# Paired 64-row products, row maxima first on VectorE, and transfers issued by GpSimd, in an attention and scan kernel

**Profiler page.** One profiled execution on the slowest core, in us unless ns is written; L12 is line 12 of the kernel. 1 busy time (PEld: TensorE's weight loads), 2 busy tenths in 40 slices (PEclk: granted clock), 3 DMA queues, 4 the chain that ended last, 5 costly groups with the idle time before them and its releaser, 6 DMA issues.

```text
span 128.1 us, 4775 instructions; the slowest of 8 cores (127.1 to 128.1 us)
## 1 busy us (share of the span) xinstructions
PE 119.6 (93%) x2033; PEld 82.0 (64%) x1862; DVE 93.9 (73%) x403; ACT 89.8 (70%) x168; POOL 44.9 (35%) x84
## 2 busy tenths in 40 slices
PE   2999898999999999699889999999999999999991
PEld 0334453775867859597357777777777777777760
DVE  5888888377998989828676767677766666677662
ACT  4007897899999769973079697795959689595500
POOL 6931969307803156743051013130211313031200
PEclk9999999999999999999999999999999999999999
DMA  3999502211121111100000001001010100101101
GB/s 110 209 271 328 201 26 60 73 36 31 36 56 35 42 50 37 46 0 5 0 0 8 0 0 47 0 5 42 5 42 5 45 3 5 42 5 42 47 0 42
DMA packets 5545, 6.53 MB, mean 51 GB/s; under 512 B 1138, under 2 KB 3892, under 8 KB 5524
## 3 DMA queue, kind: packets, MB, share of 16 engines
q1 hardware_dynamic: 5332, 6.04, 16.2%
q0 software_dynamic: 192, 0.20, 0.6%
HBM read 3.57 MB, written 1.08 MB: 36 GB/s over the span
## 4 chain that ended last, share of the span: by engine, by line
PE 76%; DVE 6%; DMA 5%; ACT 5%; issue 3%; POOL 2%; SPq 1%; DVEq 0%; POOLq 0%; ACTq 0%
PE ps_qk L1056 8%; PE ps_t L1293 7%; PE ps_s L1293 7%; PE ps_s L1026 6%; DMA qq<-qkl 5%; PE ps_v L1014 4%; PE ps_o L1293 4%; PE ps_qk L1293 4%; PE ps_x L1293 4%; PE ps_v L1293 4%; PE ps_o L1014 3%; PE ps_t L1123 2%; POOL qkl L390 2%; PE ps_s L1240 2%; PE ps_t L1110 2%
## 5 line engine op out<-in xcount | busy, mean ns | idle before, releaser
L390 POOL TENSOR_TENSOR qkl<-qk,qq 128x512 f16<-128x512 f32 x8 | 9.4, 1172 | 15.8 <-DVE qq L874 8.0
L1026 PE MATMUL ps_s<-blank 128*128 128x512 f16 x31 | 10.1, 491 | 2.3 <-DVE blank L740 2.3
L1326 PEld LDWEIGHTS <-wsh 128*128 128x128 f16 x127 | 12.2, 96 | 0.0
L1318 PEld LDWEIGHTS <-wsh 128*128 128x128 f16 x127 | 12.1, 96 | 0.0
L891 DVE TENSOR_REDUCE nmax<-ps_s 128x8 bf16<-128x1024 f32 x8 | 9.8, 1219 | 2.3 <-PE ps_s L1082 2.3
L460 POOL TENSOR_TENSOR xrl<-xr,xrh 128x128 f16<-128x128 f32 x7 | 2.9, 419 | 24.1 <-ACT xr L617 24.1
L617 ACT ACTIVATE xlh<-xo,affine 64x128 f16<-64x128 f32 x15 | 9.1, 605 | 1.5 <-DVE affine L735 1.2
L617 ACT ACTIVATE xl<-xo,affine 64x128 f32<-64x128 f32 x14 | 8.5, 605 | 0.2
L557 ACT ACTIVATE gst<-gst,eps 128x1 f32<-128x1 f32 x2 | 0.6, 294 | 11.3 <-DVE gst L711 11.3
L647 ACT ACTIVATE res<-xo,wtb 64x128 f32<-64x128 f32 x16 | 8.2, 515 | 0.3
L1026 PEld LDWEIGHTS ps_s<-blank 128*128 128x128 f16 x31 | 3.7, 125 | 7.5 <-issue 3.8
(11 more groups left out here) (343 smaller groups left out, 511.2 us busy)
## 6 DMA issues: line engine op xcount, KB each, us to landing
raw<-x_taps SPq DMA_DIRECT2D x8, 256.0 KB, 7.9
out<-og SPq DMA_DIRECT2D x8, 132.0 KB, 1.7
xo<-x_rows SPq DMA_DIRECT2D x3, 256.0 KB, 3.0
kk<-kk SPq DMA_DIRECT2D x16, 32.0 KB, 1.9
qq<-qkl SPq DMA_DIRECT2D x16, 32.0 KB, 1.9
kl<-qkl SPq DMA_DIRECT2D x10, 32.0 KB, 1.9
wtb<-w_conv SPq DMA_DIRECT2D x1, 289.0 KB, 6.6
xo<-x_rows SPq DMA_DIRECT2D x2, 128.0 KB, 5.2
```

The source lines that it names most:

```text
L390: nc.gpsimd.tensor_tensor(qkl[s][:], qk[s % 2][:], qq[s][:], ALU.subtract).then_inc(qkl_done, 1)
L1026: nc.tensor.matmul(to, blank[:, 0:P], blank[:], start=True, stop=True)
L1318: nc.tensor.ldweights(wsh[:, 0, :])
L1326: nc.tensor.ldweights(wsh[:, 0, :])
```

**Starting point.**

| what | value |
|---|---|
| time, median of 3 runs (all runs) | 130.19 us (129.96, 130.19, 134.06) |
| profiled execution: its own time | 129.88 us |
| profiled execution: span of the slowest core (all: 127.1 to 128.1) | 128.1 us |
| granted TensorE clock by core | 0.987 to 0.998 |
| busy: PE, DVE, ACT, POOL | 93%, 73%, 70%, 35% of the span |

**Task.**

```python
def _L0_conv_ref(X, Wq, bq, Wk, bk, Wv, bv):      # 3x3 convolutions, dilation 2, 32 channels
    q = _conv_same(X, Wq, bq); k = _conv_same(X, Wk, bk); v = _conv_same(X, Wv, bv)
    scores = jnp.einsum('bhqf,bhkf->bhqk', q, k)  # each image row attends within itself
    attn = jax.nn.softmax(scores, axis=-1)
    return jnp.einsum('bhqk,bhkf->bhqf', attn, v)

def _L1_conv_ref(inputs, w, b):                   # a scan over the 128 columns, from the last
    def step(h, xcol):
        g = jax.nn.relu(conv_col(xcol + h) + b)   # 5 taps along H
        return (g, g)
    ...
x = x + _L0_conv_ref(_gn(x), ...)                 # x: (8, 64, 128, 32) float32
x = x + _L1_conv_ref(_gn(x), ...)
```

**Change tried.** Seven parts. (1) In groups 1 to 5 the low products, and in groups 2 to 6 the scores, run over 64 partitions instead of 32 (`kl` is zeroed at the start, so its other rows add nothing; the scores take the low part of q with them and wait for its transfer too). (2) In groups 1 to 5 the row maximum is added in 16 products of 64 rows and 64 columns, in pairs on different halves, eight before and eight behind the next group's scores, instead of 8 of 128 rows and 128 columns. (3) The transfers of k and of low q of groups 2 to 6 for j = 1 are issued by GpSimd, not SyncE. (4) GpSimd makes the float32 normalised input `xn` of groups 4 to 7, and ScalarE makes the float16 part `xh` of these straight from the raw input. (5) VectorE takes the row maximum first in each step, and changes the order of the rest. (6) `conv_v(1)` stands ahead of `shifted_scores(0)`. (7) At the end, the statistics of group 7 stand ahead of those of group 6, and GpSimd's split of the scan's weights moves from step 1 to step 3.

```diff
 def move(g, s):                                   # SyncE
+    shared = 1 if 2 <= g < NG - 1 else 2
     sp.wait_ge(qq_done, g + 1)
-    for j in range(2):
+    for j in range(shared):
         sp.dma_start(kk[s][q[j]], kk[s][k[j]]).then_inc(k_moved[s], 16)
     sp.wait_ge(qkl_done, g + 1)
-    for j in range(2):
+    for j in range(shared):
         sp.dma_start(qq[s][k[j]], qkl[s][q[j]]).then_inc(ql_moved[s], 16)
...
 def lo_qk(g, s):                                  # GpSimd
     pool.wait_ge(qq_done, g + 1)
+    if 2 <= g < NG - 1:
+        pool.dma_start(kk[s][near], kk[s][far]).then_inc(k_far[g - 2], 16)
     pool.wait_ge(qk_done, g + 1)
     nc.gpsimd.tensor_tensor(qkl[s][:], qk[s % 2][:], qq[s][:], ALU.subtract).then_inc(qkl_done, 1)
+    if 2 <= g < NG - 1:
+        pool.wait_ge(qkl_done, g + 1)
+        pool.dma_start(qq[s][far], qkl[s][near]).then_inc(q_far[g - 2], 16)
...
 def step(g, s, quarter):                          # GpSimd
     if exists(g + 2):
         lo_qk(g + 2, (s + 2) % 4)
-    if g == 1:
+    if g == 0:
+        full_x(4)
+    if exists(g + 5):
+        full_x(g + 5)                             # xn = raw * sc1 + bi1, 128x512 float32
+    if g == 3:
         split_scan_weights()
...
 def step(g, s, quarter):                          # ScalarE
     ...
     if g == 0:
         evac_v(1, 1)
-        normalise(4, 0, 1)
     if exists(g + 4):
         hi(g + 4, s)                              # from raw, not from xn, where g >= 4
-    if exists(g + 5):
-        normalise(g + 5, (s + 5) % 4, quarter + (s + 5) // 4)
...
 def step(g, s, quarter):                          # VectorE
+    row_max(g, s2)
     if g >= 2:
         normed(g - 2, s2)
-    row_max(g, s2)
     if g >= 1:
-        lo_exp(g - 1, 1 - s2, ...)
         lo_v(g, s2)
+        lo_exp(g - 1, 1 - s2, ...)
     ...
-    if exists(g + 3):
-        lo(g + 3, (s + 3) % 4)
     if exists(g + 2):
         copy_hi(g + 2, (s + 2) % 4)
+    if exists(g + 3):
+        lo(g + 3, (s + 3) % 4)
...
-stats2(NG - 2)
 dve.wait_ge(resid_first, 1)
 stats2(NG - 1)
+stats2(NG - 2)
...
 def scores(g, s, quarter):                        # TensorE
-    pe.wait_ge(k_moved[s], quarter * 32 + 32)
+    moved(g, k_moved[s], k_far)
+    wide = 2 <= g < NG - 1
+    if wide:
+        moved(g, ql_moved[s], q_far)
     ...
-    rows = slice(2 * C * j, 2 * C * j + C)
+    rows = slice(2 * C * j, 2 * C * j + (2 * C if wide else C))
...
 def shifted_scores(g, s, quarter, behind_lows=None):
     ...
     k_lows_moved(g, s, quarter)
+    wide = 1 <= g < NG - 2
     for tp in range(TP):
         for j in range(2):
-            rows = slice(2 * C * j, 2 * C * j + C)
+            rows = slice(2 * C * j, 2 * C * j + (2 * C if wide else C))
             nc.tensor.matmul(shifted_bank(g, j)[:, tp, :], kl[s][rows, cols], qq[s][rows, cols], ...)
+    def less_max(j, part, columns):
+        for tp in range(TP):
+            yield nc.tensor.matmul(shifted_bank(g, j)[:, tp, columns],
+                                   nmax[s % 2][part, j, tp:tp + 1].to_broadcast([part.stop - part.start, P]),
+                                   identb[part, columns], ...)
+    def interleaved(swap):                         # j = 0 on one half of the rows, j = 1 on the other, in turn
+        both = [slice(0, P // 2), slice(P // 2, P)]
+        runs = [less_max(j, both[(j + swap) % 2], both[(j + swap) % 2]) for j in range(2)]
+        for pair in zip(*runs):
+            last = pair[1]
+        return last
+    if wide:
+        pe.wait_ge(max_done, g + 1)
+        interleaved(0).then_inc(near_halves, 1)
+        behind_lows()                              # the scores of g + 1
+        pe.wait_ge(near_halves, g)
+        interleaved(1).then_inc(shifted, 1)
+        return
     behind_lows()
     pe.wait_ge(max_done, g + 1)
     for j in range(2):
         for tp in range(TP):
             (128 rows, 128 columns, as before)
...
 if g == 0:                                        # TensorE, step 0
     conv_qk(2, 2, lambda: scores(0, 0, 0))
+    conv_v(1, 1)
     shifted_scores(0, 0, 0)
-    conv_v(1, 1)
```

More of the change, by code:

```diff
@@ L243, in build @@
         gn_in = sem("gn_in"); gn_rows = sem("gn_rows"); std_ok = sem("std_ok"); agg_ok = sem("agg_ok"); own_ok = sem("own_ok"); base_ok = sem("base_ok"); eps_added = sem("eps_added"); inverse_ok = sem("inverse_ok"); over_ok = sem("over_ok"); inner_ok = sem("inner_ok"); gn1_ok = sem("gn1_ok"); gn2_ok = sem("gn2_ok")
-        xn_done = sem("xn_done"); xn1_ok = sem("xn1_ok"); hi0_rest = sem("hi0_rest"); hi_done = sem("hi_done"); lo_done = sem("lo_done")
+        xn_done = sem("xn_done"); xn1_ok = sem("xn1_ok"); xn_pool = sem("xn_pool"); hi0_rest = sem("hi0_rest"); hi_done = sem("hi_done"); lo_done = sem("lo_done")
         qk_mm = sem("qk_mm"); v_mm = sem("v_mm"); kk_done = sem("kk_done"); qk_done = sem("qk_done"); factors = sem("factors"); qk_factors = sem("qk_factors"); qkl_done = sem("qkl_done"); qk_scales = sem("qk_scales")
-        qq_done = sem("qq_done"); k_moved = [sem(f"k_moved{s}") for s in range(4)]; ql_moved = [sem(f"ql_moved{s}") for s in range(4)]; kl_moved = [sem(f"kl_moved{s}") for s in range(4)]; kl_by_pool = [sem(f"kl_by_pool{i}") for i in range(len(BY_POOL))]
-        v_done = sem("v_done"); s_mm = sem("s_mm"); max_done = sem("max_done"); shifted = sem("shifted"); shifted_half = sem("shifted_half")
+        qq_done = sem("qq_done"); k_moved = [sem(f"k_moved{s}") for s in range(4)]; ql_moved = [sem(f"ql_moved{s}") for s in range(4)]; kl_moved = [sem(f"kl_moved{s}") for s in range(4)]; k_far = [sem(f"k_far{i}") for i in range(NG - 3)]; q_far = [sem(f"q_far{i}") for i in range(NG - 3)]; kl_by_pool = [sem(f"kl_by_pool{i}") for i in range(len(BY_POOL))]
+        v_done = sem("v_done"); s_mm = sem("s_mm"); max_done = sem("max_done"); near_halves = sem("near_halves"); shifted = sem("shifted"); shifted_half = sem("shifted_half")
         exp_done = sem("exp_done"); exp_half = sem("exp_half"); pl_done = sem("pl_done"); pl_pool = sem("pl_pool"); norm_first = sem("norm_first"); t_first = sem("t_first"); resid_first = sem("resid_first"); vh_done = sem("vh_done"); pv_mm = sem("pv_mm"); recip = sem("recip"); norm_done = sem("norm_done")
@@ L350, in _ @@
                 nc.gpsimd.memset(xh[s][:], 0.0)
+            for s in range(4):
+                nc.gpsimd.memset(kl[s][:], 0.0)
             nc.gpsimd.memset(gr_lo[:], 0.0).then_inc(consts, 1)
@@ L386, in lo_qk @@
             def lo_qk(g, s):
+                near, far = slice(2 * C, 3 * C), slice(3 * C, 4 * C)
                 pool.wait_ge(qq_done, g + 1)
+                if 2 <= g < NG - 1:
+                    pool.dma_start(kk[s][near], kk[s][far]).then_inc(k_far[g - 2], 16)
                 pool.wait_ge(qk_done, g + 1)
                 nc.gpsimd.tensor_tensor(qkl[s][:], qk[s % 2][:], qq[s][:], ALU.subtract).then_inc(qkl_done, 1)
+                if 2 <= g < NG - 1:
+                    pool.wait_ge(qkl_done, g + 1)
+                    pool.dma_start(qq[s][far], qkl[s][near]).then_inc(q_far[g - 2], 16)
                 if g in BY_POOL:
@@ L398, in _, with full_x @@
                 lo_qk(g, g)
+            def full_x(g):
+                pool.wait_ge(raw_in[g], 16)
+                pool.wait_ge(lo_done, g - 1)
+                half = TP // 2
+                pieces_of = ((slice(0, half), bi1), (slice(half, TP), bi1l)) if g == NG - 1 else ((slice(0, TP), bi1),)
+                for rows, offset in pieces_of:
+                    last = nc.gpsimd.tensor_scalar(xn[:, g % 2, rows], raw[:, g, rows], sc1[:], offset[:], ALU.mult, ALU.add)
+                last.then_inc(xn_pool, 1)
             def split_scan_weights():
@@ L409, in split_scan_weights @@
                 pool.wait_ge(gn1_ok, 1)
-                pool.wait_ge(qkl_done, 4)
+                pool.wait_ge(qkl_done, 6)
                 link(nc.gpsimd.tensor_scalar(cst_w[64:65, :], b_row[64:65, :], G_TOP, -G_TOP, ALU.min, ALU.max))
@@ L501, in normalise @@
                 act.wait_ge(raw_in[g], 16)
-                if not isinstance(g, int) or g >= 2:
+                if g >= 2:
                     act.wait_ge(lo_done, g - 1)
-                first, last = (bi1f if g == 0 else bi1), (bi1l if g == NG - 1 else bi1)
-                if first is last:
-                    nc.scalar.activation(xn[:, s % 2], raw[:, g], ACT.Identity, bias=first[:], scale=sc1[:]).then_inc(xn_done, 1)
+                if g:
+                    nc.scalar.activation(xn[:, s % 2], raw[:, g], ACT.Identity, bias=bi1[:], scale=sc1[:]).then_inc(xn_done, 1)
                 else:
                     half = TP // 2
[L509 to L514, removed]
+                    inner_cols = slice(DIL, DIL + W)
+                    nc.scalar.activation(xh[0][:, 0:half, inner_cols], raw[:, 0, 0:half], ACT.Identity, bias=bi1f[:],
+                                         scale=sc1[:]).then_inc(hi_done, 1)
```

(56 more changed lines are left out.)

**Effect.** Run time went up by 2.2%.

| | before | after |
|---|---|---|
| time, median (all runs) | 130.07 us (129.69 to 134.06, 4 runs) | 133.04 us (132.53 to 134.28, 4 runs) |
| ratio of the times, 95% interval | | 1.0219 [1.017, 1.0268] |
| profiled execution: its own time | 129.88 us | 134.28 us |
| its span: slowest core; the other seven | 128.1; 127.1 to 127.7 us | 132.5; 129.0 to 129.4 us |
| first product of the scan, by core | 63.85 to 64.85 us | 65.8 to 66.2 us, core 6: 67.39 us |

The changed kernel is slower, by 2.2% (1.7 to 2.7% by the interval). In the profiled executions the last row says that all of the loss, but for the final store of core 6, lies ahead of the scan.

A forecast was written before the change was run, and what follows sets the result against it. TensorE was taken to bound the attention half, at 5.28 us a group, with VectorE close behind at 4.95. Gains of 0.6 + 0.8 + 0.35 = 1.75 us took 130.19 to 128.4 us, range 127.0 to 130.1.

The forecast's parts named there:

- The value product moved into a 0.63 us wait: Attention half: group 1's value product fills TensorE's wait for group 0's lows of q, saving 0.6 us for all groups behind.
- The maxima in 16 half products: Row maxima on TensorE: 0.35 us for 0.55, so 0.2 us a group, 0.8 us over four groups; lows and scores unchanged.
- a case, at 0.1 us: TensorE products of one height save row-height changes, 0.1 us in four groups; with a shorter 3.72 us transfer, 127.2 us.
- The statistics of the last group ahead of the one before it: End of attention half: statistics of group 7 run while GpSimd still adds group 6, saving one step, 0.35 us.
- Normalising leaves ScalarE for GpSimd, both with room.: Attention half: normalising moves between two engines said to have room; no cost was entered in the sum.
- The groups behind it are hidden by the last transfer of lows.: Groups behind the last q, k product give no gain, hidden by a 3.72 us transfer that stays on SyncE.
- The other side: Wide scores wait for lows GpSimd delivers late; row maxima hold VectorE: 0.8 us in five groups, 132.4 us; slower, chance 0.08.

**Why the prediction was wrong.**

The forecast was 128.4 us, range 127.0 to 130.1; the measured time is 133.04 us for 130.07, 2.2% over before (ratio 1.0219 [1.017, 1.0268]). The main cause: the issuing of two transfers in each of groups 2 to 6 was given to GpSimd. With them put back on SyncE, and all else of the change kept, the kernel took 131.58 us, 1.0059 [1.0012, 1.0106]; with these issues alone added to the kernel before, 130.90 us, 1.0072 [1.0048, 1.0097]. The second cause hangs on the first: TensorE stood for 2.5 of the 6 us from 48 to 54 us, and behind that the slowest core ran at 0.50 of its clock for 3 us. With dummy products in that hole the changed kernel took 131.59 us, 1.0117 [1.0042, 1.0191], and no core's clock fell. With both, 130.54 us, 1.0044 [1.0024, 1.0063]. So each of the two undone alone gives back about 1.5 of the 2.97 us, and both together 2.5 us (2.3 us by the ratios). The two are not shares that add up, as the hole that lowers the clock also comes with the issues undone, on some cores; about 0.5 us stays with the rest of the change and the dummies.

- **The value product moved into a 0.63 us wait, 0.6 us.** Right: no idle time is left before the first shifted scores, and on core 6 the next q, k product starts at 23.75 us for 24.38.
- **The maxima in 16 half products, 0.2 us a group, with no gain for lows and scores.** The gain was there, but not where it was put. The four parts of a group took 1.03 us for 1.36, 0.33 us less: the maxima about 0.1 us less, half of the forecast, and the high products, lows and scores together about 0.2 us less. The latter had been named as a case, at 0.1 us, and not counted; that products of one height spare a change of height is its reason, which no run tested. Yet at the last q, k product only 1.0 us of the forecast 1.4 was there; part of the rest went where the scores of group 3 waited 0.57 us for the lows of q.
- **The statistics of the last group ahead of the one before it, 0.35 us.** The right kind, half the size. From VectorE's last residual to the parts of the statistics it took 1.07 us before and 0.89 us after: 0.18 us.
- **"Normalising leaves ScalarE for GpSimd, both with room."** This is the step that failed: the sum put GpSimd's added work at nothing, the normalising by this word and the issues by leaving them out. The issues cost 1.5 us here; no run gave the normalising back to ScalarE, so its own price is not known. Room was read as idle time, and GpSimd had 3 to 4 us of it a group. But what it does there is not free for VectorE. Two issues of 0.5 us, a wait of 0.3 us and 3.8 us of splitting weights made GpSimd start its half of the low exponential at 47.35 us, over VectorE's half. VectorE's subtraction took 2.10 us for 0.68, and VectorE had no slack: 5.62 of 6 us busy before, 5.80 after. The copy of k of group 7 began at 49.0 to 49.2 us, or began at 47.5 and was itself held for 1.65 us (cores 1 and 5); before, it began at 48.2 to 48.7 us. With the issues on SyncE it came at 47.0 to 48.1 us. The Trainium skill, page "SBUF — State Buffer", section "Who interferes with whom", names a copy as an operation that can take both port pairs and lets the first to issue block the other; the held copy agrees in its end, 0.16 us behind that of GpSimd's operation.
- **"The groups behind it are hidden by the last transfer of lows."** This failed too. The 3.72 us of that transfer were the slowest core's alone; on the other seven it landed in 1.8 to 2.0 us before. And the forecast took the stretch behind the last q, k product as fixed and looked for gains in it alone. It grew: the scores of group 6 came 0.8 us later than before in the mean (waiting for the lows of q, whose two halves now had to be in), those of group 7 1.6 to 2.6 us later (53.2 to 53.7 us for 51.1 to 51.8).
- **The other side, 132.4 us by late lows and a held VectorE.** The mechanism was named, and with it the culprits; only its chance, 0.08, was far too small, and the clock was not in it. It had guessed 0.8 us in each of five groups; the loss came nearly all at the last two.
- **VectorE's new order** was not the fault. In the old order the changed kernel took 133.70 us, 1.0254 [1.0183, 1.0325]. Nor is the later place of the weight split enough of a cause: put back to step 1 it relieved the last subtraction (1.13 us) and made 135.91 us, 1.0417 [1.0353, 1.0481], as the same jam came two groups earlier and all eight cores fell to half of the clock there.

What would have come without the jam can be seen with the issues on SyncE, on the four cores where k of group 7 landed in time. Their scans started at 62.63 to 63.91 us, 0.5 to 1.65 us ahead of the same cores before, 1.2 us in the mean, against a forecast of 1.75. A program on 8 cores takes the time of its worst one, though: in two of ten executions of that kernel no core's mean clock was under 0.986, and these took 129.79 and 129.94 us, no more than 0.3 us under the kernel before.

What no run took apart is the normalising on GpSimd, as said, and the scores that now wait for the lows of q: in the changed kernel that wait was 0.9 to 1.7 us ahead of the scores of group 6, and with the issues on SyncE it was gone. No run kept the issues and gave these scores their 32 rows back.

What stays open: why a transfer of k of group 7 lands 3.2 to 3.6 us after its issue on six cores of the changed kernel and 1.8 to 1.9 us on the other two. On those six the scores of group 7 start 4.1 to 4.5 us behind the copy's start, before on all cores 2.9 to 3.4 us. On core 0 a single instruction packet ran just ahead of that transfer's own packets; this view is of the DMA queues there, 50.80 to 51.00 us (packets, MB, share of 16 engines):

```profile
q8 instruction: 1, 0.02, 40.0%
q1 hardware_dynamic: 1, 0.00, 0.3%
```

A share of 40% of 16 engines over 0.2 us is 1.3 us on one of them. With the issues on SyncE, core 2, late as well, had one at 50.0 us, between the packets of a late transfer and their end; core 7, in time, had one too, at 49.4 us, when nearly all packets were through. That fits a fetch in front of the last packets, but no run took it away. Nor is it shown why the clock fell on three cores of the changed kernel (on 1 and 5 behind a stand of 1.7 us, on 6 behind a second one) and not on core 2, which stood as long as core 6 (1.32 and 1.31 of 3 us busy), nor why core 6's final store ended 4.3 us behind its last computation, for 2.3 us on core 0.

**What to carry to other kernels.**

Before work is given to GpSimd, look at what VectorE runs in the same microseconds, not at GpSimd's idle share: an issue of a transfer there took 0.5 us and a wait of 0.3 us, and pushed the next operation onto one of VectorE's. When a change frees time ahead of the last product of a stage, follow the chain from that product to the next stage anew, with every transfer at its late landing. And count a hole on TensorE twice, once for itself and once for the clock behind it, on the worst of the cores: here stands of 1.7 us were followed by half of the clock on some cores and not on others. A few dummy products in the hole are a cheap test.

**What the runs showed of the hardware.**

- VectorE's subtraction of 512 elements took 0.68 us, also wholly inside two GpSimd issues (50.81 to 51.81 us in the changed kernel), and 2.10 us across a GpSimd issue and operation; its copy took 0.28 us alone and up to 1.65 us. GpSimd is stretched too: its low part of q and k took 1.17 us, and 1.49 and 2.22 us beside VectorE.
- 64-row products with 64 columns, in pairs on disjoint halves, start about 15 to 28 ns apart: 8 in 0.12 us ahead of the scores, 8 in 0.22 us behind them, where 8 of 128 rows and columns took 0.46 us.
- The granted clock stayed at 1.00 on a core where TensorE was busy 1.32 of 3 us, and fell to 0.50 on another with 1.31, and on two more behind one stand of 1.7 us. With the hole filled to 5.05 of 6 us and more, it fell on none of the eight.
- The same 32 KB transfer within SBUF, issued by SyncE, landed in 1.8 us on some cores and in up to 3.9 us on others, in one execution (the one with all issues on SyncE).
